# Two top-2 expert layers computed by expert: tokens sorted into per-expert regions in DRAM, 256-row blocks instead of all experts for all tokens

## The diff under test

Layers 0 and 3 call a new phase. It computes for every row the two best experts and, with prefix sums (a matmul with a triangular matrix), the place of the row in the region of each of the two. GpSimd scatters every normalised row twice into a DRAM buffer sorted by expert. VectorE then works out a plan: how many 256-row blocks each expert has (at least one), where they start, and how many there are. Every engine loops over the blocks with loop counts read from SBUF: SyncE loads a block of 256 rows, TensorE turns it and runs one expert on it, GpSimd stores its result to a second DRAM buffer. At the end GpSimd gathers the two result rows of every node, and VectorE adds them with their shares. The second buffer (31 or 33 blocks, 1 KB a row) is filled with zeros first, as are the 256 rows behind each region's last. The new phase keeps all of x and of the normalised x in SBUF.

```diff
+PAIR = 2 * P
+REGION = NP + PAIR
...
+def sparse_moe_phase(nc, name, ident_dram, before_dram, x_dram, out_dram, sorted_dram, result_dram, router, gate, w1, act_1, b1,
+                     w2, b2, w3, b3, inner_norm=None):
...
+    BLOCKS = TILES + Ex
...
+        xs = s.sb("xs", [P, 2, F])
+        xT = s.sb("xT", [P, 2, PAIR])
+        h1 = s.sb("h1", [P, MB, PAIR])
+        h2 = s.sb("h2", [P, 2, PAIR]) if deep else None
+        last_h = h2 if deep else h1
+        ys = s.sb("ys", [P, 2, F])
+        pA = [s.ps(f"pA{j}", [P, 512]) for j in range(4)]
+        pX = s.ps("pX", [P, 3 * 512])
+        pS = s.ps("pS", [P, 512])
...
+        def blocks_of(eng, run):
+            for e in range(Ex):
+                first = eng.value_load(first_block[0:1, e:e + 1], min_val=0, max_val=BLOCKS - 1)
+                n = eng.value_load(block_count[0:1, e:e + 1], min_val=1, max_val=BLOCKS)
+                with eng.Fori(0, n) as i:
+                    run(e, first + i)
+        def block_total(eng):
+            return eng.value_load(total[0:1, 0:1], min_val=1, max_val=BLOCKS)
+        with nc.Block() as block:
+            @block.sync
+            def _(sp):
+                sp.dma_start(x[:, tiles_of(0), :], rows(x_dram, 0, GROUP * P)).then_inc(x_loaded[0], 16)
+                for to, of in consts:
+                    sp.dma_start(to, of, allow_slow_non_contiguous=True).then_inc(const_loaded, 16)
+                for g in range(1, GROUPS):
+                    sp.dma_start(x[:, tiles_of(g), :], rows(x_dram, g, GROUP * P)).then_inc(x_loaded[g], 16)
+                for to, of in weights:
+                    sp.dma_start(to, of, allow_slow_non_contiguous=True).then_inc(weights_loaded, 16)
+                sp.wait_ge(zero_set, 1)
+                sp.dma_start(result_dram.rearrange("(a p) n -> p a n", p=P),
+                             zero[:].rearrange("p (a n) -> p a n", a=1).to_broadcast([P, 2 * BLOCKS, F]))\
+                    .then_inc(result_cleared, 16)
+                sp.wait_ge(plan_ready, 1)
+                for e in range(Ex):
+                    n = sp.value_load(rows_of[0:1, e:e + 1], min_val=0, max_val=NP)
+                    sp.dma_start(sorted_dram[bass.ds(n + e * REGION, PAIR), :].rearrange("(a p) n -> p a n", p=P),
+                                 zero[:].rearrange("p (a n) -> p a n", a=1).to_broadcast([P, 2, F])).then_inc(cleared, 16)
+                sp.wait_ge(cleared, 16 * Ex)
+                sp.wait_ge(scattered, 16 * 2 * TILES)
+                with sp.Fori(0, block_total(sp) + 1) as b:
+                    row = sp.value_load(row_of[0:1, bass.ds(b, 1)], min_val=0, max_val=Ex * REGION - PAIR)
+                    sp.wait_ge(xs_turned, b + 1)
+                    sp.dma_start(xs[:], sorted_dram[bass.ds(row, PAIR), :].rearrange("(a p) n -> p a n", p=P))\
+                        .then_inc(xs_loaded, 16)
+                for g in range(GROUPS):
+                    sp.wait_ge(combined, g + 1)
+                    sp.dma_start(rows(out_dram, g, GROUP * P), x[:, tiles_of(g), :]).then_inc(stored, 16)
+                sp.wait_ge(stored, 16 * GROUPS)
+                sp.wait_ge(weights_loaded, 16 * len(weights))
...
+                pool.sem_inc(xs_turned, 1)
+                pool.sem_inc(ys_ready, 1)
+                pool.dma_start(primed[:], ident_dram[0:1, :]).then_inc(ys_stored, 16)
+                def wait_apart(sem, value):
+                    pool.wait_ge(sem, value)
+                    pool.sem_inc(pool_waited, 1)
+                for g in range(GROUPS):
+                    wait_apart(place_ready, g + 1)
+                    for t in range(g * GROUP, (g + 1) * GROUP):
+                        for c in range(2):
+                            pool.indirect_dma_start(out=sorted_dram, in_=xn[:, t, :], in_offset=None,
+                                                    out_offset=rows_at(place_i[:, c, t:t + 1])).then_inc(scattered, 16)
+                wait_apart(plan_ready, 1)
+                wait_apart(result_cleared, 16)
+                with pool.Fori(0, block_total(pool)) as b:
+                    wait_apart(ys_ready, b * 2 + 3)
+                    pool.dma_start(result_dram[bass.ds(b * PAIR, PAIR), :].rearrange("(a p) n -> p a n", p=P), ys[:])\
+                        .then_inc(ys_stored, 16)
+                wait_apart(ys_stored, block_total(pool) * 16 + 16)
+                wait_apart(found_ready, 1)
+                wait_apart(scattered, 16 * 2 * TILES)
+                for t in range(TILES):
+                    for c, to in enumerate((xn, second)):
+                        pool.indirect_dma_start(out=to[:, t, :], out_offset=None, in_=result_dram,
+                                                in_offset=rows_at(found_i[:, c, t:t + 1])).then_inc(gathered[t // GROUP], 16)
...
+                act.wait_ge(weights_loaded, 16 * len(weights))
+                act.wait_ge(plan_ready, 1)
+                def run(e, b):
+                    for j in range(HID):
+                        act.wait_ge(hidden_product, b * HID + (j + 1))
+                        if j < MB:
+                            to, bias = h1[:, j, :], ha[:, e, j:j + 1]
+                        else:
+                            to, bias = h2[:, j - MB, :], hb[:, e, j - MB:j - MB + 1]
+                        act.activation(to, pA[j][:, 0:PAIR], act_1, bias=bias).then_inc(hidden_ready, 1)
+                blocks_of(act, run)
...
+                    if step > 0:
+                        pe.wait_ge(best_ready, step)
+                        if step > 1:
+                            pe.wait_ge(place_ready, step - 1)
+                        pairs = both[:].rearrange("p t e -> p (t e)")
+                        nc.tensor.matmul(pS[:, 0:GROUP * Ex], earlier[:], pairs, start=True, stop=True)
+                        nc.tensor.matmul(pS[:, 256:256 + GROUP * Ex], ones[:], pairs, start=True, stop=True)\
+                            .then_inc(prefix_ready, 1)
+                def turn():
+                    for a in range(2):
+                        for k in range(2):
+                            c = k * PAIR + a * P
+                            last = nc.tensor.transpose(pX[:, c:c + P], xs[:, a, k * P:(k + 1) * P], ident[:])
+                    last.then_inc(xs_turned, 1)
+                def run(e, b):
+                    pe.wait_ge(xs_ready, b + 1)
+                    for m in range(MB):
+                        for k in range(2):
+                            last = nc.tensor.matmul(pA[m][:, 0:PAIR], wa[:, e, k, m * P:(m + 1) * P], xT[:, k, :],
+                                                    start=(k == 0), stop=(k == 1))
+                        last.then_inc(hidden_product, 1)
+                    pe.wait_ge(xs_loaded, b * 16 + 32)
+                    turn()
+                    if deep:
+                        pe.wait_ge(hidden_ready, b * HID + MB)
+                        for m in range(2):
+                            for k in range(2):
+                                last = nc.tensor.matmul(pA[MB + m][:, 0:PAIR], wb[:, e, k, m * P:(m + 1) * P], h1[:, k, :],
+                                                        start=(k == 0), stop=(k == 1))
+                            last.then_inc(hidden_product, 1)
+                    pe.wait_ge(hidden_ready, b * HID + HID)
+                    pe.wait_ge(ys_ready, b * 2 + 1)
+                    for a in range(2):
+                        for k in range(KC):
+                            last = nc.tensor.matmul(pX[:, (a + 1) * 512:(a + 1) * 512 + F], last_h[:, k, a * P:(a + 1) * P],
+                                                    wc[:, e, k, :], start=(k == 0), stop=(k == KC - 1))
+                        last.then_inc(out_product, 1)
+                pe.wait_ge(weights_loaded, 16 * len(weights))
+                pe.wait_ge(plan_ready, 1)
+                pe.wait_ge(xs_loaded, 16)
+                turn()
+                blocks_of(pe, run)
...
+                def put(g):
+                    mine = tiles_of(g)
+                    dve.wait_ge(prefix_ready, g + 1)
+                    for t in range(GROUP):
+                        dve.tensor_tensor(offset[:, t + 1, :], offset[:, t, :], pS[:, 256 + t * Ex:256 + (t + 1) * Ex], ALU.add)
+                        dve.drain()
+                    dve.tensor_tensor(spot[:], offset[:, 0:GROUP, :], pS[:, 0:GROUP * Ex].rearrange("p (t e) -> p t e", e=Ex),
+                                      ALU.add)
+                    dve.drain()
+                    dve.tensor_copy(offset[:, 0, :], offset[:, GROUP, :])
+                    for c in range(2):
+                        dve.tensor_tensor(picked[:, c, mine, :], best[:, c, mine, :], spot[:], ALU.mult)
+                    dve.drain()
+                    dve.tensor_reduce(place[:, :, mine], picked[:, :, mine, :], AX.X, ALU.add)
+                    dve.drain()
+                    dve.tensor_copy(place_i[:, :, mine], place[:, :, mine])
```

(61 more changed lines are left out.)

338 lines of the change are left out of this document (336 added, 2 removed).

## The computation

```python
# layer 0: 6 experts, three matrix products each
rh = relu(features @ router_w1 + router_b1)
expert_logits = softmax(rh @ router_w2 + router_b2)
top_w, top_i = top_k(expert_logits, 2)
routing_weights = softmax(top_w)
h1 = relu(einsum('bsd,edh->bseh', features, expert_w1) + expert_b1)
h2 = relu(einsum('bseh,ehf->bsef', h1, expert_w2) + expert_b2)
expert_out = einsum('bsef,efo->bseo', h2, expert_w3) + expert_b3
combined = sum(take_along_axis(expert_out, top_i) * routing_weights)

# layer 3: 8 experts, hidden size 512
xn = layernorm(x) * gamma + beta
top_vals, top_idx = top_k(xn @ Wr + br, 2)
w_full = one_hot-spread softmax(top_vals)
for e in range(8):
    h = gelu(xn @ W1[e] + b1[e], approximate=False)
    y = y + (h @ W2[e] + b2[e]) * w_full[..., e]
```

## The kernel as it stood

| what | before |
|---|---|
| median of 3 runs | 6163.13 us (6152.06 to 6172.48) |
| the profiled execution's own time | 6154.65 us |
| its span | 6153.1 us |
| TensorE matmul busy (PE) | 3905.6 us (63%) |
| VectorE busy (DVE) | 2619.1 us (43%) |
| ScalarE busy (ACT) | 1354.4 us (22%) |
| GpSimd busy (POOL) | 1086.7 us (18%) |
| hidden products L517, from `all_xT` and from `ffn_h`, x2400 and x1120 | 670.9 us and 315.1 us |
| output product L547, x3000 | 697.9 us |
| mean DMA rate over the span | 95 GB/s |

### One profiled run, no edit

One profiled execution on the slowest core, in us unless ns is written; L12 is line 12 of the kernel. 1 busy time (PEld: TensorE's weight loads), 2 busy tenths in 40 slices (PEclk: granted clock), 3 DMA queues, 4 the chain that ended last, 5 costly groups with the idle time before them and its releaser, 6 DMA issues. The chain is left out here.

```text
span 6153.1 us, 58554 instructions
## 1 busy us (share of the span) xinstructions
PE 3905.6 (63%) x18927; PEld 3148.5 (51%) x18927; DVE 2619.1 (43%) x3350; ACT 1354.4 (22%) x2799; POOL 1086.7 (18%) x1159
## 2 busy tenths in 40 slices
PE   1042444444444359973777709998489559689999
PEld 1021333333333247752777607776288448567777
DVE  8724555566655431115777622111456420321111
ACT  0000111111111122220444403333055200022222
POOL 0025555555555400011000030000000000000000
PEclk9985777677777669985888858999599779789999
DMA  0034555555555430001333341000344344300000
GB/s 3 11 118 133 158 168 163 174 171 161 171 169 168 124 96 13 17 27 40 129 128 134 164 107 57 13 9 21 59 161 138 103 160 168 103 27 9 9 9 9
DMA packets 296943, 584.35 MB, mean 95 GB/s; under 512 B 76086, under 2 KB 206796, under 8 KB 286764
## 3 DMA queue, kind: packets, MB, share of 16 engines
q0 software_dynamic: 83440, 265.92, 15.1%
q1 hardware_dynamic: 199036, 235.65, 11.5%
q10 hardware_dynamic: 14400, 81.93, 4.0%
HBM read 435.91 MB, written 147.47 MB: 95 GB/s over the span
## 5 line engine op out<-in xcount | busy, mean ns | idle before, releaser
L1115 PE MATMUL gnn_p_msg<-gnn_msg,gnn_ident 128*128 128x264 f32 x2088 | 665.9, 488 | 956.1 <-issue 783.2
L1115 PEld LDWEIGHTS gnn_p_msg<-gnn_msg,gnn_ident 128*128 128x128 f32 x2088 | 505.0, 248 | 1116.9 <-issue 811.9
L1059 POOL DMA_INDIRECT gnn_got<-kv,gnn_index x928 | 879.8, 948 | 649.0 <-DVE gnn_msg L1174 373.4
L663 DVE SCALAR_TENSOR_TENSOR ffn_acc<-ffn_pC,ffn_gates,ffn_acc 128x256 f32<-128x256 f32 x550 | 245.0, 480 | 1250.3 <-PE ffn_pC L547 1250.3
L547 PE MATMUL ffn_pC<-ffn_wc,ffn_h 128*128 128x256 f32 x3000 | 697.9, 392 | 13.0 <-DVE ffn_acc L652 13.0
L517 PE MATMUL ffn_pA<-ffn_all_xT,ffn_wa 128*128 x2400 | 670.9, 436 | 6.2 <-ACT ffn_h L467 6.2
L547 PEld LDWEIGHTS ffn_pC<-ffn_wc,ffn_h 128*128 128x128 f32 x3000 | 590.6, 197 | 106.2 <-DVE ffn_acc L652 20.5
L517 PEld LDWEIGHTS ffn_pA<-ffn_all_xT,ffn_wa 128*128 128x128 f32 x2400 | 459.4, 192 | 199.3 <-issue 10.8
L467 ACT ACTIVATE ffn_h<-ffn_pA,ffn_hb 128x256 f32<-128x256 f32 (+1 forms) x560 | 294.8, 528 | 835.1 <-PE ffn_pA L517 835.1
L1542 PE MATMUL tables_p_pair<-tables_spread,tables_hot 128*128 128x100 f32 x3328 | 408.3, 290 | 5.4 <-DVE tables_hot L1516 5.4
L1542 PEld LDWEIGHTS tables_p_pair<-tables_spread,tables_hot 128*128 128x128 f32 x3328 | 406.2, 206 | 10.6 <-DVE tables_hot L1516 10.6
(11 more groups left out here) (302 smaller groups left out, 3736.6 us busy)
## 6 DMA issues: line engine op xcount, KB each, us to landing
weight_table<-tables_weight_slab SPq DMA_DIRECT2D x13, 3200.0 KB, 9.2
count_table<-tables_count_row SPq DMA_DIRECT2D x13, 3200.0 KB, 10.2
gnn_slab<-weight_table ACTq DMA_DIRECT2D x25, 1600.0 KB
gnn_cell<-count_table ACTq DMA_DIRECT2D x50, 576.0 KB, 3.8
ffn_x<-x SPq DMA_DIRECT2D x30, 640.0 KB
state<-gnn_out SPq DMA_DIRECT2D x116, 136.0 KB
gnn_got<-kv,gnn_index POOLq DMA_INDIRECT x928
gnn_cell<-count_table ACTq DMA_DIRECT2D x25, 448.0 KB, 3.4
```

The source lines that it names most:

```text
L1059: pool.indirect_dma_start(out=got[k][:, r, :], out_offset=None, in_=kv_dram, in_offset=rows_at(index[k][:, r:r + 1])).then_inc(gathered[k] ...
L1115: last = nc.tensor.matmul(p_msg[v][:, 0:MSG], ident[:], msg[v][:, r].rearrange("p h d -> p (h d)"), start=(r == 0), stop=(r == R))
```

## A guess before measuring

TensorE was taken to bound the expert loops of layers 0 and 3. Removing 589 us, less 150 for tails and 95 in front, gave 344 us, shaded to 335: predicted 5828 us, range 5745 to 5955 us.

## On the chip

Faster: a run takes 7.9% less time than it did.

The changed kernel takes 5672.62 us (median; 5667.19 to 5684.15), the kernel before 6160.5 us beside it: ratio 0.921, 95% interval 0.9199 to 0.9221. The profiled execution of the changed kernel has a span of 5685.4 us.

The account below looks back on a forecast made before the run.

Parts of the forecast that it names:

- Removed columns of matmul come off the end one for one: Expert loops of layers 0 and 3: TensorE sets the pace and everything else hides behind it, 589 us less.
- The block count: New block loops: 6400 rows with two experts each plus padding make about 28 blocks in layer 0, 29 in layer 3.
- the time of one block: New block loops: 6.3 and 8.1 us of TensorE work, estimated at 8.8 and 9.8 us a block in layers 0 and 3.
- the raise: Block time: 6.3 to 8.8 and 8.1 to 9.8 us for last activation, hand-overs, loop registers and somewhat lower clock.
- where the old loops begin and end: Removed expert loops: taken as 413 us in layer 0 and 706 us in layer 3.
- The tails: Behind each block loop: 50 gathers at 1.25 us, with last store, sum and output about 75 us, 150 us for both.
- The stretches in front: Before the block loops: places, plan, clearing and first block's load add 45 and 50 us; most scatters hide behind routing.
- The sum: Whole kernel: 589 less 150 less 95 gives 344 us less.
- The forecast's last step, from 344 to 335: Whole kernel: the summed gain of 344 us is shaded to 335 us.
- The strongest way to a slower kernel: Block loops: round trips with half-clock matmuls, 57 blocks of 16.5 us, about 6230 us; chance of slower by over 0.3%: 0.04.

## Looking back

### Why the forecast had the right direction and too small a gain

The measured outcome has one main cause: matmul time removed where TensorE was the limit. In the two layers the expert work went from 1175 us (434.5 + 740.6) to 436 us (205.1 + 231.1), 739 us less, and TensorE's matmul time in these stretches fell by 734 us (from 1139 to 405). Of that 104 us are given back in front of the loops and 152 us behind them, which leaves 483 us by the marks of the timelines; 488 us were measured. With only layer 3 changed the kernel was 373 us faster, as that layer's marks say (375 us).

Point by point:

- "Removed columns of matmul come off the end one for one" was right: 734 us less of matmul time went with 739 us less of expert work. TensorE had been busy 398.6 of 413 us and 694.2 of 706 us, at a granted clock of 0.96 and 0.99. The loops that replaced these are again TensorE's: busy 181 of 206 us and 224 of 232 us, at 0.99. Most of the idle time in the first of them is one wait of 0.64 us a block for the last activation, 18.6 us in all.
- The block count was right to one: 28 and 29 forecast, 29 and 29 found.
- **The first step that failed is the time of one block.** The forecast had 6.3 and 8.1 us of TensorE work from the rows, held that only one block is in flight, and so raised this to 8.8 and 9.8 us for hand-overs, registers and "a somewhat lower clock". Measured: 6.92 and 7.81 us. Without the raise the forecast's own numbers give 411 us for both layers (28 blocks of 6.3 us and 29 of 8.1 us) where 436 were measured; the raise made it 530, and 94 us of it were not there. The next block is under way before this one has ended: its rows are loaded a block ahead, its transpositions fill the wait for the hidden activations, and the copy of its turned rows lies under the product that follows (the second hidden product in layer 0, the output product in layer 3). With the transpositions moved behind the last product, nothing else changed, a block took 8.41 and 9.30 us and the launch 89 us more. So the forecast's block was near that of a loop without this overlap. The clock did not fall either, 0.99 over the loops. The four transpositions take 0.60 us and not 0.96: they had been priced from a row of the routing part, 0.24 us each, where the granted clock was 0.56 (2225 to 2240 us of the kernel before). The diff showed the order of the block, and once the loops before were under way, TensorE waited 9 and 7 us in all in them, never over 0.9 us at a time.
- **The second is where the old loops begin and end.** The forecast took 413 and 706 us, the lengths of two windows that lie inside the loops. Layer 0's loop ran from 2294.5 to 2728.9 us and layer 3's from 5412.5 us to the end: 434.5 and 740.6 us. 56 us of removed work were missed.
- The tails were right: 150 us forecast, 152 found. Taking half of the gathers out, 25 a layer, shortened the end of layer 3 by 31.3 us and that of layer 0 by 31.8 us, so the 1.25 us from start to start of GpSimd's indirect DMAs is the price. The Trainium skill (Perfetto Trace Analysis, DMA Instruction, SWDGE) says that the profile's end of such an instruction is the end of descriptor generation and not of the data's movement. The trace agrees: VectorE's first sum of the last group starts 2.8 us after the last gather's start (5673.97 to 5676.78), though that gather shows 0.95 us.
- The stretches in front were about right: 95 us forecast, 104 found (48 and 56). 13.2 and 15.4 us of the new fronts pass from the first clearing of a region's end, which waits for the plan, to the first block's load, which waits for the clearing (2332.77 to 2345.95 and 5357.56 to 5372.99). Layer 3 alone in the new form gave 373 us where the forecast's numbers gave 297 for it.
- The sum: 344 us forecast, plus 94, plus 56, minus 9 and 2 for the front and the tails, is 483. The forecast's last step, from 344 to 335, had no row behind it.
- The strongest way to a slower kernel, blocks as round trips through DRAM with TensorE at half clock, did not come about. Loading each block twice, one load after the other, moved the launch by 7 us, inside the intervals, and left the block at 6.92 us. The store needs 2.5 us from issue to landing; it was not tested by a run, but in the trace VectorE writes the stored buffer again only 5.0 us after the store's issue, released by TensorE and not by the store. The Trainium skill (DMA: Bandwidth & Descriptors, Anatomy of one DMA) gives 2.0 us plus the bytes over 436 GB/s for a DMA issued by GpSimd, an estimate of 2.6 us for 256 KB; the trace agrees.

The range failed because its two largest terms erred to the same side, and the allowance for unknowns had been put into the middle instead of the range.

### What to carry to other kernels

When a dense loop is replaced by a loop over blocks, price a block by laying its own instructions in program order against each other, hand-over by hand-over, and ask which wait has independent work placed in it; add nothing on top that has no row. Measure a removed stretch from its first to its last instruction, not by a window that lies inside it. Row-wise gathers and scatters are priced by GpSimd's spacing, here 1.25 us per 128 rows, and those behind the last block are paid in full: once the blocks were cheap, the 78 us behind each loop became a sixth of layer 3's phase and a fifth of layer 0's.

### What the runs showed of the hardware that was not expected

- TensorE's clock was back within the first block. In front of the block loops the granted clock was 0.56 and 0.50, where TensorE was busy 44 of 125 us and 39 of 154 us, and over the whole loops it was 0.99. The first hidden product of layer 3 took 5.62 us, those after it 3.62 us:

```profile
5377.88 5.62 PE L1004 MATMUL ffn_pA<-ffn_xT,ffn_wa 128*128 128x256 f32 x16 [0.85 <-DVE ffn_xT L1204]
...
5387.70 3.62 PE L1004 MATMUL ffn_pA<-ffn_xT,ffn_wa 128*128 128x256 f32 x16
```

- Transpositions follow the clock too, and four in a row cost far less than four times one. The first four of each loop, at a granted clock of 0.50, took 1.09 us, those inside the loops 0.60 us. One alone is recorded with 0.27 us (the median of 240; the longest 0.45), so in a row the next starts about 0.11 us after the last, an estimate from 0.60 and 0.27 us:

```profile
5375.94 1.09 PE L997 MATMUL ffn_pX<-ffn_ident,ffn_xs 128*128 128x128 f32 x4 [42.31 <-DMA ffn_xs<-by_expert]
```

The Trainium skill (TensorE: Matmul & The Clock Gate, Part 4: PE-mode transpose) gives about 275 ns for one 128x128 transposition of bf16 in a kernel; the trace agrees for float32, with 273 ns. It also says that the full clock does not engage for transpose mode; here the transpositions stood between products at a granted clock of 0.99 and ran faster than at 0.50, and no run shows what they do to the clock by themselves.

- VectorE's plan took 4.9 us in layer 0 (2326.4 to 2331.3) and 15.3 us in layer 3 (5336.7 to 5352.0), with the same instructions at nearly the same sizes. In layer 3 idle times of up to 2.25 us stand between them that no wait explains, most of them while GpSimd issues scatters, and two more of 0.83 and 1.20 us after its last one:

```profile
5349.19 0.20 DVE L1164 SCALAR_TENSOR_TENSOR ffn_used<-ffn_expert,ffn_used 128x34 f32<-128x34 f32 x1 [1.22 <-issue]
5350.62 0.20 DVE L1167 TENSOR_TENSOR ffn_used<-ffn_used,ffn_expert 128x34 f32<-128x34 f32 x1 [1.14 <-issue]
...
5359.06 0.21 DVE L1180 TENSOR_TENSOR ffn_found<-ffn_found,ffn_place 128x50 f32<-128x50 f32 x1 [0.83 <-issue]
5360.47 0.19 DVE L1182 CAST ffn_found_i<-ffn_found 128x50 int32<-128x50 f32 x1 [1.20 <-issue]
```

The four other runs show the same in layer 3 (12.4 to 14.9 us). It is not a matter of that layer, nor of the scatters alone: in layer 0 ten idle times of this kind, up to 1.84 us, stand just in front of the plan (2313 to 2325.2 us), and during the plan only one of 0.43 us, though four scatters were issued in it. The cause was not tested and stays open. As the clearing of the region ends waits for the plan, it is worth about 10 us of the 56 us that layer 3's front grew by (an estimate, 15.3 less 4.9).
